# Three pieces of side work moved to later places in the queues of VectorE and GpSimd of a fused decoder layer

### Which function is being tuned?

```python
x = x + attention(layernorm(x))        # 16 heads, 4 key heads, rotary, window of 128
x = x + fp8(layernorm(x)) @ fp8(ctx)   # amax over the whole tensor, scale, clip, round to e4m3
x = x + experts(layernorm(x))          # top 4 of 32 experts, silu(x @ g) * (x @ u) @ d

def fp8(x):
    scale = 448.0 / max(amax(abs(x)), 1e-12)
    q = clip(x * scale, -448.0, 448.0).astype(float8_e4m3fn)
    return q.astype(float32) / scale
```

### What was edited?

The low parts of `wo2` and `wo3` go from before to behind the queries' low part in GpSimd's turns 4 and 5 (`wo1` was there already, in turn 3). The context's rounding is cut in two: scaling and clipping stay at the end of VectorE's turn 8, the two operations that make the rounding constant go to the end of turn 9, and GpSimd's two operations from turn 8 to turn 10. The second norm of the own rows goes from turn 9 to turn 11. The `DOWN` low part of chunk 0 goes from the end of VectorE's turn 15 to turn 17, behind the low part of the last transposed probabilities. No operation is added or taken away.

```diff
 # VectorE
-                def ctx_round():
+                def ctx_scaled():
                     raw = ctx_raw[:, OWN, :]
                     link(dve, dve_chain, dve_links, nc.vector.tensor_scalar(
                         raw, raw, q_scale[:, 1:2], FP8_MAX, ALU.mult, ALU.min))
                     link(dve, dve_chain, dve_links, nc.vector.tensor_scalar(
                         raw, raw, -FP8_MAX, None, ALU.max))
+
+                def ctx_magic_of():
+                    raw = ctx_raw[:, OWN, :]
                     link(dve, dve_chain, dve_links, nc.vector.tensor_scalar(
                         ctx_tmp[:].bitcast(U32), raw.bitcast(U32), EXP_BITS, None, ALU.bitwise_and))
                     nc.vector.tensor_scalar(ctx_tmp[:], ctx_tmp[:], FP8_MIN_NORMAL, ROUND_TO_4_BITS,
...
                     pt_half(turn - 2, 2)
+                    if turn == 17:
+                        low_of_chunk(dve, nc.vector, 0, DOWN)
                     if turn >= 1:
                         rotate_query(turn + 1, 0)
...
                     if turn == 5:
                         ctx_largest()
-                    if turn == 9:
+                    if turn == 11:
                         own_second_norm()
                     pt_half(turn - 1, 1)
-                    if turn == 15:
-                        low_of_chunk(dve, nc.vector, 0, DOWN)
                     if turn == CTX_AFTER - 1:
-                        ctx_round()
+                        ctx_scaled()
+                    if turn == CTX_AFTER:
+                        ctx_magic_of()
 # GpSimd
                     normalise(turn, 0)
-                    if turn == 5:
-                        lower_piece("wo3")
-                    if turn == 4:
-                        lower_piece("wo2")
                     if turn == 0:
                         lower_piece("wq3")
                     if turn >= 1:
                         query_low(turn + 1, 1)
-                    if turn == 3:
-                        lower_piece("wo1")
-                    if turn == CTX_AFTER - 1:
+                    if 3 <= turn <= 5:
+                        lower_piece(f"wo{turn - 2}")
+                    if turn == CTX_AFTER + 1:
                         ctx_rounding()
                     normalise(turn, 1)
```

### Where does the old version spend its time?

How to read it: one execution, slowest core, us unless ns; L and a number is a source line. 1 busy time by engine, 2 the same in 40 slices (tenths; PEclk the granted TensorE clock), 3 DMA queues, 4 the chain that set the end, 5 groups by cost and what they waited for, 6 DMA issues and landing times.

```text
span 283.1 us, 5715 instructions; the slowest of 8 cores (280.9 to 283.1 us)
## 1 busy us (share of the span) xinstructions
PE 262.6 (93%) x1851; PEld 238.8 (84%) x1851; DVE 241.0 (85%) x650; ACT 216.5 (76%) x558; POOL 191.9 (68%) x159
## 2 busy tenths in 40 slices
PE   5587788999998999999979999999999989999996
PEld 2366577888998999899979998999999978779995
DVE  0659979999989899799999997989898685866983
ACT  1377699999999989697869896977978879148631
POOL 0048669856799895668778674669576849509970
PEclk9999999999999999999999999999999999999999
DMA  6876312000020000000008100000059000490000
GB/s 139 275 235 197 96 54 74 2 0 3 1 78 0 0 2 3 0 1 2 0 1 294 41 3 0 2 1 2 0 178 318 9 2 0 137 334 31 1 2 20
DMA packets 4781, 17.99 MB, mean 64 GB/s; under 512 B 912, under 2 KB 1808, under 8 KB 3600
## 3 DMA queue, kind: packets, MB, share of 16 engines
q1 hardware_dynamic: 4752, 17.63, 19.8%
HBM read 17.50 MB, written 0.13 MB: 62 GB/s over the span
## 4 chain that ended last, share of the span: by engine, by line
PE 67%; DVE 14%; ACT 10%; issue 5%; DMA 2%; POOL 0%; DVEq 0%; ACTq 0%; POOLq 0%
PE proj_ps L485 16%; PE acc_ps L485 10%; PE o_ps L485 10%; PE score_ps L485 6%; PE pt_ps L551 5%; PE score_ps L538 3%; PE gate_ps L485 3%; PE up_ps L485 3%; PE gate_ps L704 3%; ACT probs L860 3%; DVE q_rot L1086 2%; DMA x_res<-x_in 2%; PE acc L763 2%; DVE q_rot L1069 2%; ACT swap L819 2%
## 5 line engine op out<-in xcount | busy, mean ns | idle before, releaser
L860 ACT ACTIVATE probs<-probs,row_max 128x128 f32<-128x128 f32 (+1 forms) x128 | 57.2, 450 | 7.7 <-DVE row_max L1105 6.9
L1519 POOL TENSOR_TENSOR probs<-probs,row_inv 128x512 f32<-128x512 f32 (+1 forms) x32 | 47.9, 1499 | 9.0 <-DVE row_inv L1128 9.0
L1492 POOL TENSOR_TENSOR swap<-swap,sin_sb 128x512 f32<-128x512 f32 x32 | 46.2, 1445 | 8.5 <-ACT swap L820 8.4
L485 PE MATMUL proj_ps<-xnt_hi,proj_hi 128*128 128x256 f32 x160 | 47.7, 298 | 3.1 <-DVE q_rot L1069 1.1
L485 PE MATMUL proj_ps<-xnt_hi,proj_lo 128*128 128x256 f32 x160 | 45.2, 283 | 0.0
L485 PE MATMUL proj_ps<-xnt_lo,proj_hi 128*128 128x256 f32 x160 | 45.2, 282 | 0.0
L1086 DVE TENSOR_TENSOR q_rot<-q_rot,swap 128x512 f32<-128x512 f32 x32 | 40.3, 1259 | 0.1
L485 PEld LDWEIGHTS proj_ps<-xnt_hi,proj_hi 128*128 128x128 f32 x160 | 30.6, 192 | 5.5 <-DVE q_rot L1069 1.9
L485 PE MATMUL acc_ps<-out_hi,o_hi 128*128 128x256 f32 x120 | 33.8, 282 | 0.0
L485 PE MATMUL acc_ps<-out_lo,o_hi 128*128 128x256 f32 x120 | 33.5, 280 | 0.0
L485 PE MATMUL acc_ps<-out_hi,o_lo 128*128 128x256 f32 x120 | 33.5, 279 | 0.0
(11 more groups left out here) (252 smaller groups left out, 819.7 us busy)
## 6 DMA issues: line engine op xcount, KB each, us to landing
raw_middle<-expert_in SPq DMA_DIRECT2D x3, 1152.0 KB, 12.6
raw_end<-expert_in SPq DMA_DIRECT2D x3, 1152.0 KB, 12.2
raw_early<-expert_in SPq DMA_DIRECT2D x2, 1152.0 KB, 9.4
stage<-wq_in SPq DMA_DIRECT2D x4, 512.0 KB, 4.7
stage<-wo_in SPq DMA_DIRECT2D x4, 512.0 KB, 4.4
x_res<-x_in SPq DMA_DIRECT2D x4, 256.0 KB, 6.0
ctx_raw<-ctx_in SPq DMA_DIRECT2D x1, 1024.0 KB, 8.8
stage<-wk_in SPq DMA_DIRECT2D x1, 512.0 KB, 7.5
```

The lines of the kernel that those rows point to most:

```text
L485: last = nc.tensor.matmul(dst, a, b_, start=start and n == 0, stop=stop and n == 2, skip_group_check=skip)
L860: last = nc.scalar.activation(p, p, ACT.Exp, bias=row_max[:, s % 2, h, blk:blk + 1], scale=-1.0, accum_out=row_sum[:, s % 2, h, blk:blk + 1])
L1492: nc.gpsimd.tensor_tensor(v, v, sin_sb[:].unsqueeze(1).to_broadcast([P, 2, T]), ALU.mult).then_inc(rope_sin, 1)
L1519: nc.gpsimd.tensor_tensor(p, p, inv, ALU.mult).then_inc(prob_norm, 1)
```

### How long did it take before?

| | before |
|---|---|
| time, median of 3 | 285.84 us |
| profiled execution: its time, its span on the slowest core | 284.87 us, 283.1 us |
| TensorE matmul busy | 262.6 us (93%) |
| VectorE busy | 241.0 us (85%) |
| ScalarE busy | 216.5 us (76%) |
| GpSimd busy | 191.9 us (68%) |
| chain that ended last, by engine | PE 67%, DVE 14%, ACT 10%, issue 5%, DMA 2% |

### What was predicted before the run?

TensorE, nearly always busy through the turns, was taken as the bound, so only its waits count: 0.2, 1.1 and 0.9 us sum to 2.2 us, from 285.84 to 283.6 us, range 282.3 to 285.2.

### Faster or slower?

Change in run time: -0.81%.

The kernel after takes 283.39 us (median of 4 runs, 282.40 to 284.81), the kernel before 286.04 us (median of 4). The ratio is 0.9919, with a 95% interval of 0.9892 to 0.9946: faster by 0.8%, or 2.65 us between the medians. The profiled execution of after took 284.81 us.

What follows compares the result with a forecast made beforehand.

Steps and rivals of the forecast that it cites:

- Turn 4, the weights' low parts: TensorE's 0.72 us wait for the queries' low part goes, most returns behind VectorE's context reduction a turn later; 0.2 us counted.
- Turn 8, the rounding in two halves: Two 0.43 us operations leave VectorE's queue ahead of the maxima TensorE awaits; 0.85 us counts, 1.1 us with turn 9.
- smaller waits in turn 9: TensorE's smaller waits in turn 9 shrink a little with the lag, bringing turn 8's 0.85 us to 1.1 us.
- Turns 15 to 17, the chunk's low part: TensorE's 1.30 us wait behind the 1.81 us low part goes; 0.9 us stays, as VectorE idles 1.92 us at the new place.
- The way to the other side: Turn 17's low part delays the last output's by 1.8 us, new 1 us waits in turns 10 and 11; about 287.5 us.

### Why was the prediction right in its total and wrong in two of its terms?

The time was forecast at 283.6 us, 2.2 us less than before; 283.39 us was measured (ratio 0.9919, 0.9892 to 0.9946). The main cause of the gain is the context's rounding cut in two: with this part alone (GpSimd's two operations and the own norm moved with it, the low parts of weights where they were) the kernel ran at a ratio of 0.9968 (0.9952 to 0.9984), TensorE's turn 9 was 1.2 us shorter, and on the cores with an undisturbed clock the span from TensorE's first scores to the end fell from 257.54 to 256.3-256.5 us. The whole change brings that span to 256.1 us in the median of the cores, so 1.2 of its 1.4 us is the rounding's. That the total came out so near the forecast is in part luck: the traces show 1.4 us and not 2.2, and the first comparison gave more than that; timed again, the same kernel had a ratio of 0.9944 (0.9925 to 0.9963), 1.6 us. What lies before the first scores took 23.4 to 25.6 us on the cores before and 23.4 to 26.8 us in two traces after and was not shortened; part of the spread is the first load of x, whose first use on VectorE began at 5.4 to 7.5 us before and at 5.3 to 8.0 us after.

**Turn 4, the weights' low parts.** Forecast: TensorE's wait of 0.72 us for the queries' low part goes, and most of it comes back a turn later, for VectorE's reduction of the whole context; 0.2 us stays. The way back was foreseen and the size was off: in the median of the cores TensorE's turn with the wait became 0.92 us shorter, the first half of the next (up to the third of its four scores), behind the reduction, 1.09 us longer, so 0.17 us was lost. With the reduction over half of the context (1.20 us instead of 2.27 us; the other half is left out of the fp8 scale) TensorE's wait there was gone and that turn 1.08 us shorter, which shows that VectorE's queue, with this reduction and what stands behind it, takes the gain back, and not the moved weight. ScalarE, whose work releases that queue, started no sooner, since it had been waiting for other matmuls: its work on that turn's output began 65.1 us after TensorE's first scores before and 65.2 us after (core 2). What the forecast did not have is the copy behind the reduction: in three traces with the whole change (one of them with GpSimd's inverse root moved as well) 24 cores in all, it took 0.77 to 0.81 us on the fifteen where GpSimd had begun on the queries' low part 0.01 to 0.05 us before it, and 0.23 us on the nine where GpSimd had not. The half turn behind the reduction took 7.02 us on the fifteen and 6.42 us on the nine, against 5.94 us before; so on the nine nearly 0.4 us of the gain stays, and on the fifteen nearly 0.2 us is lost.

**Turn 8, the rounding in two halves.** Forecast: two operations of 0.43 us leave VectorE's queue ahead of the maxima that TensorE waits for, and all of the 0.85 us counts; with 0.25 us for smaller waits in turn 9 this gives 1.1 us. Measured: 0.65 us in the first half of TensorE's turn 9 and 0.55 us in the second, 1.2 us. The term was right in size, its two parts were not, and the wait of 0.93 us that it named is still there; the one that went is a wait of 0.49 us just before it, for the maxima as well. It also took the 0.43 us for what the operations cost in any case, and they took so little because GpSimd stood idle beside them. With GpSimd's two rounding operations moved alone, the constant's two operations took 2.00 and 1.37 us, each ending 0.3 us behind an instruction of GpSimd; TensorE stood still for 3.0 us, its clock was at 0.50 for the next 6.5 us, and the span grew by 4.7 us. The Trainium skill, "SBUF — State Buffer", section "SBUF: two separate sides", describes the shared port pair of these engines as a lock held for a whole instruction; those two ends agree with it. The change escapes this because in turn 9 the two operations fall at 153.20 to 154.08, where GpSimd had ended at 153.25 and waited until 154.09. That the rotation in VectorE's turn 9 became shorter (0.68 us against 2.29 us, no longer beside GpSimd's normalising) probably makes the 0.55 us; no run shows that by itself. The own norm, which left turn 9 too, can't make it: before, it began at 155.34, when TensorE had started on the scores of the next turn, at 153.57.

**Turns 15 to 17, the chunk's low part.** Forecast: of 1.30 us that TensorE waits, 0.9 us is won and kept, for at the new place VectorE had been idle for 1.92 us. Measured: turn 16 is 0.85 us shorter, and at the new place TensorE waits for nothing. But 0.45 us is given back behind the attention, so the term was 0.4 us. What failed is the step from room on VectorE to a gain that is kept: GpSimd was at work beside that room. Its inverse root, which began at 231.37 while the moved low part ran on VectorE (230.21 to 232.25), took 1.42 us instead of 0.70 us, and its later low parts came later by as much against VectorE's work. VectorE's variance operation then fell beside the last of them and took 0.62 us instead of 0.17 us, in a chain that TensorE waits for. When, in the kernel after, the inverse root was moved ahead into a wait of GpSimd and nothing else changed, it took 0.69 us, the variance 0.17 us, and the stretch from the last output projection to the first expert matmul was again 10.44 us instead of 10.89.

The way to the other side, with the last output's low part late by 1.8 us and new waits in turns 10 and 11, did not come about: turns 10 and 11 are unchanged within 0.05 us.

### What carries over to other kernels?

A wait taken from the engine that bounds a kernel is kept only if the next place where another queue just keeps up has slack: look for waits of almost nothing in the turn behind, not only for the long ones. Before work leaves GpSimd, see which VectorE operations had their short times because GpSimd was waiting just then, for the wait was what kept the two apart. And where the start of a kernel varies by 2 us from core to core, compare the same matmuls in both traces, from the first that is past the start: here that gave 1.4 us in the median of the cores, the same to 0.1 us in two runs, where the medians of the time gave 2.65 us and the repetition 1.6 us. Look at each core, too: a median of eight can hide two values, here 0.6 us apart.

### What was not expected of the hardware?

A VectorE operation on as little as two elements per partition can be held until GpSimd is done: 0.17 us alone, 0.62 us when it started 0.59 us before the end of a GpSimd subtraction. Some hundredths of a microsecond decide who waits: a copy of 128 elements per partition took 0.23 us where it began no later than GpSimd's subtraction, and 0.77 to 0.81 us where it began 0.01 to 0.05 us after it, so that cores with the same program differed by 0.6 us. And one late pair of VectorE operations cost nearly as much in TensorE's clock as in the waiting for them: the half turn with the wait took 8.31 us instead of 5.79, and after 3.0 us of standing still the granted clock was 0.50 for 6.5 us, and the second half of that turn took 10.61 us instead of 8.68.
